# A vision-tower layer in float32: keys and half of the queries are projected first, then the scores begin; values and the other queries are spread over the first three attention units

### What does this kernel compute?

```python
h = tok_ref(log_dt, Lambda, x, 1024)            # (32, 128, 1024), state-space kernel: the prelude
h = concatenate([cls_tok, h], axis=1)           # 129 tokens
n = layernorm(h)
q = n @ wq.T  # 32 heads of 32;   k, v = n @ wk.T, n @ wv.T  # 8 heads of 32
q, k = rope(q), rope(k)
scores = q @ k.T / sqrt(32), causal
attn = softmax(scores);  out = attn @ v
h = h + out @ wo.T
h = h + layernorm(h) @ (sum_k alphas_k * bases_k).T
```

### What does the change do?

The list of steps is put in another order. The key row of the class token and the keys come first, from panel 1, whose low half gets a semaphore of its own (`key_panel_low`); values now follow query blocks 0 to 3, two ahead of the first scores and two in unit 0. Query blocks 4 to 7 move into units 0 to 2 (one, two, one). In those three units a unit's scores are all taken at its start, and the exponentials get places of their own. The splits of panels 5 to 8 move with them, and the two buffer places of the value and the key panel are swapped for the panels that follow. From unit 3 on the output projections are moved by a few slots. No arithmetic is added or left out.

```diff
-    s = [("ns", 2), ("n", 2), ("ns", 3), ("cv",), ("n", 3)] + x(2) + [("kp", 0)] + x(3) + [("kp", 1)]
-    s += [("split", 2), ("v", 0), ("cvt",), ("v", 1), ("low", 2), ("ck",)]
-    s += [("v", 2), ("ckt",), ("v", 3), ("split", 3), ("low", 3), ("k", 0)]
-    s += [("split", 4), ("k", 1)]
-    s += [("low", 4), ("split", 5)]
-    s += [("q", 0), ("low", 5), ("q", 1), ("split", 6), ("q", 2), ("low", 6), ("q", 3)]
-    s += [("split", 7), ("q", 4), ("sums", 6), ("low", 7)]
+    s = [("ns", 2), ("n", 2), ("ns", 3), ("ck",), ("kp", 0), ("n", 3)] + x(2) + [("kp", 1)] + x(3) + [("split", 2)]
+    s += [("cv",), ("ckt",), ("cvt",), ("low", 2), ("k", 0), ("split", 3), ("k", 1), ("q", 0), ("low", 3), ("q", 1)]
+    s += [("split", 4), ("q", 2), ("low", 4), ("q", 3), ("v", 0), ("v", 1)]
...
     fill = {
-        (0, 1): [("q", 5)], (0, 2): [("sums", 7)], (0, 3): [("split", 8)],
-        (1, 1): [("q", 6), ("low", 8)], (1, 2): [("sums", 8)], (1, 3): [("oc", 0)],
-        (2, 0): [("q", 7)], (2, 1): [("oc", 1)], (2, 2): [("split", 9)], (2, 3): [("low", 9), ("oc", 2)],
-        (3, 0): o(0, 0, 0), (3, 1): o(0, 0, 1) + [("sums", 9)], (3, 2): o(0, 0, 2), (3, 3): o(0, 0, 3) + o(1, 0, 0),
...
+        (0, 0): [("v", 2), ("sums", 6)], (0, 1): [("v", 3), ("split", 5)], (0, 2): [("low", 5), ("q", 4)],
+        (1, 0): [("split", 6)], (1, 1): [("low", 6), ("q", 5)], (1, 2): [("split", 7), ("sums", 7), ("q", 6)], (1, 3): [("low", 7)],
+        (2, 1): [("q", 7)], (2, 2): [("split", 8), ("oc", 0), ("sums", 8)], (2, 3): [("oc", 1)],
+        (3, 0): o(0, 0, 0) + [("low", 8)], (3, 1): o(0, 0, 1), (3, 2): [("split", 9), ("oc", 2)],
+        (3, 3): o(0, 0, 2) + [("low", 9), ("sums", 9)],
...
+    first_exponentials = {
+        (0, 0): (0,), (0, 1): (1,), (0, 2): (2,), (0, 3): (3,), (1, 0): (), (1, 1): (0, 1), (1, 2): (2, 3), (1, 3): (),
+        (2, 0): (), (2, 1): (0, 1), (2, 2): (2,), (2, 3): (3,), (3, 0): (),
     }
...
+            if u < FIRST_UNITS or (u == FIRST_UNITS and j == 0):
+                exponentials = [("ex", u, k) for k in first_exponentials[u, j]]
...
+            if u < FIRST_UNITS:
+                s += [("sc", u, k) for k in range(4)] if j == 0 else []
+                s += turns + (exponentials if j < 3 else [])
...
 def place_of(panel):
-    return panel % RING if panel < F_PANEL else RING if panel == F_PANEL else (panel - 1) % RING
+    if panel < RING or panel == F_PANEL:
+        return min(panel, RING)
+    place = panel % RING if panel < F_PANEL else (panel - 1) % RING
+    return {0: 1, 1: 0}.get(place, place)
...
-                    pe.wait_ge(split_low, panel + 1)
+                    if panel == K_PANEL:
+                        pe.wait_ge(mem["key_panel_low"], 1)
+                    else:
+                        pe.wait_ge(split_low, panel + 1)
```

More of the change, by code:

```diff
@@ L258, in prelude @@
         low_ready = sem("p_low_ready")
-        p1_low = sem("p_second_panel_low")
-        mem["tokens_multiplied"], mem["tokens_evicted"], mem["early_low"], mem["rows_turned"] = multiplied, evicted, low_ready, turned
+        key_low = sem("p_key_panel_low")
+        mem["tokens_multiplied"], mem["tokens_evicted"], mem["early_low"], mem["rows_turned"], mem["key_panel_low"] = (
+            multiplied, evicted, low_ready, turned, key_low)
         def tile_parts(t, half):
@@ L417, in _ @@
             pool.wait_ge(mem["split_high"], 2)
-            pool.wait_ge(p1_low, 1)
+            pool.wait_ge(key_low, 1)
             G_.tensor_tensor(mem["w0"][:, 1].rearrange("p i n -> p (i n)"), mem["stage"][0][:],
@@ L666, in _ @@
                                     mem["w1"][:, 0].rearrange("p i n -> p (i n)").bitcast(F32),
-                                    ALU.subtract).then_inc(p1_low, 1)
+                                    ALU.subtract).then_inc(key_low, 1)
                 if i == LOW_AFTER:
@@ L745 @@
 UNITS = len(UNIT)
+FIRST_UNITS = 3
 KEY_PARTS = (slice(0, 2), slice(2, 4))
@@ L780, in schedule @@
-        (2, 0): [("q", 7)], (2, 1): [("oc", 1)], (2, 2): [("split", 9)], (2, 3): [("low", 9), ("oc", 2)],
-        (3, 0): o(0, 0, 0), (3, 1): o(0, 0, 1) + [("sums", 9)], (3, 2): o(0, 0, 2), (3, 3): o(0, 0, 3) + o(1, 0, 0),
-        (4, 0): [("oc", 3)], (4, 1): o(1, 0, 1), (4, 2): o(1, 0, 2) + [("ms", CLS)], (4, 3): o(1, 0, 3) + o(2, 0, 0) + [("m", CLS)],
-        (5, 0): y(CLS)[:1], (5, 1): o(2, 0, 1), (5, 2): y(CLS)[1:] + o(2, 0, 2), (5, 3): o(2, 0, 3) + o(0, 1, 0),
-        (6, 1): o(0, 1, 1), (6, 2): o(0, 1, 2), (6, 3): o(0, 1, 3) + [("ms", 0)] + o(1, 1, 0),
@@ L785, in schedule @@
-        (7, 0): [("m", 0)], (7, 1): o(1, 1, 1), (7, 2): o(1, 1, 2) + y(0)[:1], (7, 3): o(1, 1, 3) + [("ms", 1)] + o(2, 1, 0),
-        (8, 0): y(0)[1:] + [("m", 1)], (8, 1): o(2, 1, 1) + [("split", 10), ("low", 10)] + y(1)[:1],
+        (0, 0): [("v", 2), ("sums", 6)], (0, 1): [("v", 3), ("split", 5)], (0, 2): [("low", 5), ("q", 4)],
+        (1, 0): [("split", 6)], (1, 1): [("low", 6), ("q", 5)], (1, 2): [("split", 7), ("sums", 7), ("q", 6)], (1, 3): [("low", 7)],
+        (2, 1): [("q", 7)], (2, 2): [("split", 8), ("oc", 0), ("sums", 8)], (2, 3): [("oc", 1)],
@@ new lines, in schedule @@
+        (3, 0): o(0, 0, 0) + [("low", 8)], (3, 1): o(0, 0, 1), (3, 2): [("split", 9), ("oc", 2)],
+        (3, 3): o(0, 0, 2) + [("low", 9), ("sums", 9)],
+        (4, 0): o(0, 0, 3), (4, 1): o(1, 0, 0, 1), (4, 2): [("oc", 3)] + o(1, 0, 2) + [("ms", CLS)], (4, 3): o(1, 0, 3) + [("m", CLS)],
+        (5, 0): y(CLS)[:1] + o(2, 0, 0), (5, 1): o(2, 0, 1), (5, 2): y(CLS)[1:] + o(2, 0, 2), (5, 3): o(2, 0, 3),
+        (6, 0): o(0, 1, 0), (6, 1): o(0, 1, 1), (6, 2): o(0, 1, 2), (6, 3): o(0, 1, 3) + [("ms", 0)],
@@ L787, in schedule @@
+        (7, 0): o(1, 1, 0) + [("m", 0)], (7, 1): o(1, 1, 1), (7, 2): o(1, 1, 2) + y(0)[:1], (7, 3): o(1, 1, 3) + [("ms", 1)],
+        (8, 0): y(0)[1:] + o(2, 1, 0) + [("m", 1)], (8, 1): o(2, 1, 1) + [("split", 10), ("low", 10)] + y(1)[:1],
         (8, 2): o(2, 1, 2) + y(1)[1:], (8, 3): o(2, 1, 3) + [("ms", 2)] + o(3, 0, 0),
+    }
+    first_exponentials = {
+        (0, 0): (0,), (0, 1): (1,), (0, 2): (2,), (0, 3): (3,), (1, 0): (), (1, 1): (0, 1), (1, 2): (2, 3), (1, 3): (),
+        (2, 0): (), (2, 1): (0, 1), (2, 2): (2,), (2, 3): (3,), (3, 0): (),
@@ L792, in schedule @@
             exponentials = [("ex", quarter // 4, quarter % 4)] if 0 <= quarter < 4 * UNITS else []
+            if u < FIRST_UNITS or (u == FIRST_UNITS and j == 0):
+                exponentials = [("ex", u, k) for k in first_exponentials[u, j]]
             turns = [("t", u - 1, j)] if u >= 1 else []
             late = 1 if u == 2 else 0
-            if u < UNITS:
-                s += {0: [("sc", u, 0), ("sc", u, 1)], 1: [], 2: [("sc", u, 3)], 3: []}[j]
-            s += exponentials + turns if j == 0 else turns + exponentials
+            if u < FIRST_UNITS:
+                s += [("sc", u, k) for k in range(4)] if j == 0 else []
+                s += turns + (exponentials if j < 3 else [])
+            else:
+                if u < UNITS:
+                    s += {0: [("sc", u, 0), ("sc", u, 1)], 1: [], 2: [("sc", u, 3)], 3: []}[j]
+                s += exponentials + turns if j == 0 else turns + (exponentials if j < 3 else [])
             if u >= 2 and j == 0:
@@ L803, in schedule @@
                 s += [("on", u - 1), ("rb", u - 1)]
-            if u < UNITS and j == 1:
+            if FIRST_UNITS <= u < UNITS and j == 1:
                 s += [("sc", u, 2)]
@@ L811, in schedule @@
                 s += [("a", u - 1), ("ac", u - 1)]
+            if j == 3:
+                s += exponentials
             s += fill.get((u, j), [])
@@ L823, in banks_of @@
 def banks_of(seq):
-    attention = range(seq.index(("q", 4)), len(seq) - [step[0] for step in seq][::-1].index("pv"))
+    attention = range(seq.index(("v", 0)), len(seq) - [step[0] for step in seq][::-1].index("pv"))
     bank, before, latest, turn = {}, {}, {}, 0
@@ L1328, in item @@
                 elif kind in ("cv", "ck"):
-                    if kind == "cv":
+                    if kind == "ck":
                         pe.wait_ge(mem["early_low"], 2)
@@ L1371, in _ @@
                 elif kind == "kp":
-                    pe.wait_ge(split_low, K_PANEL + 1)
+                    pe.wait_ge(mem["key_panel_low"], 1)
                     pe.wait_ge(mem["early_low"], 6)
```

### What does the profiler show before the change?

One profiled execution on the slowest core, in us unless ns is written; L12 is line 12 of the kernel. 1 busy time (PEld: TensorE's weight loads), 2 busy tenths in 40 slices (PEclk: granted clock), 3 DMA queues, 4 the chain that ended last, 5 costly groups with the idle time before them and its releaser, 6 DMA issues.

```text
span 339.3 us, 7669 instructions; the slowest of 8 cores (332.9 to 339.3 us)
## 1 busy us (share of the span) xinstructions
PE 270.7 (80%) x3084; PEld 242.0 (71%) x3084; DVE 213.3 (63%) x371; ACT 164.2 (48%) x446; POOL 156.6 (46%) x129
## 2 busy tenths in 40 slices
PE   0026667648599999998367979998889899999996
PEld 0026567647499998886245748788778689999996
DVE  1999988999752466639515479697788575531111
ACT  2986727356715022233265398789679726030000
POOL 3496799899700028377903557200000252950000
PEclk9998779787879999999559979999999999999999
DMA  6906989754591297300330210300000030411111
GB/s 198 360 20 249 352 258 306 211 173 112 124 261 50 98 228 297 124 0 2 125 124 0 81 44 3 125 2 2 0 3 3 0 120 6 156 47 35 48 46 48
DMA packets 17203, 37.66 MB, mean 111 GB/s; under 512 B 9840, under 2 KB 12432, under 8 KB 13840
## 3 DMA queue, kind: packets, MB, share of 16 engines
q1 hardware_dynamic: 15872, 28.76, 27.7%
q0 software_dynamic: 1152, 8.39, 7.0%
q10 hardware_dynamic: 144, 0.02, 0.0%
HBM read 24.57 MB, written 8.40 MB: 97 GB/s over the span
## 4 chain that ended last, share of the span: by engine, by line
PE 60%; POOL 14%; DVE 9%; issue 7%; ACT 6%; DMA 3%; DVEq 0%; POOLq 0%; ACTq 0%; SPq 0%
PE pI L1295 30%; PE pS L1295 16%; POOL work L413 4%; POOL work L414 4%; PE pT L1397 3%; PE pO L1414 2%; PE pS L1386 2%; DMA logdt<-in_log_dt 2%; DMA stage<-in_panels 2%; PE pW L696 2%; ACT pr L1123 1%; POOL rs L1075 1%; PE pW L716 1%; POOL wsum L1053 1%; POOL phase L391 1%
## 5 line engine op out<-in xcount | busy, mean ns | idle before, releaser
L1123 ACT ACTIVATE pr<-pr,top 128x128 f32<-128x128 f32 x128 | 49.6, 395 | 7.0 <-DVE top L1241 7.0
L696 PE MATMUL pW<-pick,base 128*128 128x32 bf16 x768 | 21.2, 185 | 29.7 <-POOL pick L367 23.0
L1075 POOL TENSOR_TENSOR rs<-rs,rope 128x512 f32<-128x512 f32 x10 | 20.7, 2068 | 48.6 <-DVE KT L1193 25.4
L696 PEld LDWEIGHTS pW<-pick,base 128*128 128x128 bf16 x768 | 20.6, 102 | 30.0 <-POOL pick L367 23.0
L1295 PE MATMUL pI<-w,th 128*128 128x256 f32 x176 | 33.6, 290 | 1.3 <-DVE x L1280 1.0
L1280 DVE TENSOR_TENSOR x<-pI,x 128x256 f32<-128x256 f32 x37 | 15.6, 420 | 30.4 <-PE pI L1295 30.3
L716 PE MATMUL pW<-work 128*64 128x64 f32 x512 | 22.4, 249 | 14.7 <-POOL work L413 4.4
L716 PEld LDWEIGHTS pW<-work 128*64 128x64 f32 x512 | 20.2, 162 | 16.7 <-issue 9.9
L1397 PE MATMUL pT<-ident,pr 128*128 128x128 f32 x128 | 20.9, 287 | 12.3 <-ACT pt L1135 11.9
L1135 ACT ACTIVATE pt<-pT 128x512 f32<-128x512 f32 x32 | 18.8, 589 | 24.2 <-PE pT L1397 17.4
L1295 PEld LDWEIGHTS pI<-w,th 128*128 128x128 f32 x176 | 27.2, 191 | 2.2 <-DVE x L1280 1.7
(11 more groups left out here) (237 smaller groups left out, 817.9 us busy)
## 6 DMA issues: line engine op xcount, KB each, us to landing
stage<-in_panels SPq DMA_DIRECT2D x10, 1024.0 KB, 7.1
base<-in_bases POOLq DMA_DIRECT2D x8, 1024.0 KB, 7.4
wf<-wfs SPq DMA_DIRECT2D x4, 1024.0 KB, 8.4
stage<-wf SPq DMA_DIRECT2D x4, 1024.0 KB, 4.9
x<-x_tok SPq DMA_DIRECT2D x4, 512.0 KB, 12.0
out_tokens<-x SPq DMA_DIRECT2D x16, 128.0 KB, 1.9
x_tok<-xk SPq DMA_DIRECT2D x10, 128.0 KB, 3.6
wfs<-x_tok SPq DMA_DIRECT2D x2, 512.0 KB, 4.5
```

Of the source, the lines that this page charges most:

```text
L696: last = nc.tensor.matmul(pW[n % 2 if n < LATE else 1][:, i, OB * b:OB * (b + 1)], base[n % NBASE][:, b, P * i:P * (i + 1)], pick[:, NPART ...
L1075: nc.gpsimd.tensor_tensor(both(rs[r % 2][:]), both(rs[r % 2][:]), sin, ALU.mult).then_inc(sin_done, 1)
L1123: last = nc.scalar.activation(v, v, ACT.Exp, scale=-1.0, bias=top[par][:, 4 * j + m:4 * j + m + 1], accum_out=sums[par][:, 4 * j + m:4 * j ...
```

### What were the times without the change?

| | |
|---|---|
| median of 3 runs | 340.91 us (339.5 to 341.61) |
| profiled execution, its own time | 341.11 us |
| its span, slowest core (all cores) | 339.3 us (332.9 to 339.3) |
| TensorE busy | 270.7 us, 80% |
| VectorE busy | 213.3 us, 63% |
| ScalarE busy | 164.2 us, 48% |
| GpSimd busy | 156.6 us, 46% |
| granted TensorE clock, mean, slowest core | 0.925 |

### What happened to the run time?

The kernel now needs 4.1% less time.

| | before | after |
|---|---|---|
| median of the runs | 340.9 us | 327.37 us |
| ratio, 95% interval | | 0.9586 [0.9523, 0.9649] |
| span of the profiled execution, slowest core | 339.3 us | 323.3 us |
| TensorE busy | 270.7 us, 80% | 266.2 us, 82% |

In this document medians are over all executions and ratios leave out disturbed ones, which are some per cent longer: here one of four (337.82 us; the median of the other three is 326.88 us), in run 6 three of ten (341.20 us without them), in run 7 one of four (338.77 us), in run 2 one of four (338.51 us).

What follows compares the result with a forecast made beforehand. The prediction took TensorE to bound the kernel from 93 us on, except from 160 to 200 us. From 340.9 us it took 17 us of gain and added 4 us of new waits: 328 us, range 323 to 335.

Steps and rivals of the forecast that it cites:

- What bounds the stretch: TensorE bounds the kernel from 93 us on, except 160 to 200 us, where it is busy 26.3 of 40 us.
- The cause: At 160 to 200 us, GpSimd's order delays panel 8's load, ScalarE waits, transposes wait; little exponential-free matrix work is left.
- The bound of the gain, 17 us: At most 17 us to win at 160 to 200 us: 13.7 us of idleness plus the low clock's cost.
- The term for the low clock: Slower products around the idle stretch: about 2 us on a query block, perhaps 1 us on smaller work.
- New waits of 4 us: 4 us lost in the first three units, where ScalarE is nearly as loaded as TensorE, and in unit 3.
- Scores 11 us earlier: First scores come about 11 us earlier, as four value products and one more query block move behind them.
- The way to the other side: Fixed ScalarE and VectorE orders stall TensorE 4 to 6 us per unit; about 342 us; within 1% had chance 0.06.

Runs made afterwards that it cites:

- run 6: The kernel before with the split of panel 8 moved to unit 1 and query block 4 alone behind the first scores; 342.05 us, ratio 0.9995.
- run 7: The kernel after with the splits of panels 7 and 8 moved right behind the split of panel 6, at the start of unit 1; 339.05 us, ratio 0.9872.
- run 2: The kernel before with GpSimd's sum of panel 6 ahead of the rotary passes of query block 4; 338.52 us, ratio 0.9904.

### Why was the prediction right?

The forecast was 328 us, and the kernel takes 327.37 us. Point by point:

**What bounds the stretch: right.** It was said that TensorE is the limit except between 160 and 200 us, where it stood idle for 13.7 us, and that the clock fell there. As a mean over the cores the first three attention units held 13.8 us of idle time; after the change 2.4 us, and on the slowest core the granted clock from 150 to 200 us is 1.00 where it had been 0.59 and 0.56 for 20 us.

**The cause: right in both halves, and both are needed.** The main cause of the gain is that TensorE no longer stands idle in the first three attention units, for two reasons that work together. First, ScalarE no longer stands, with exponentials behind it, before a weight panel whose load is still under way (6.2 us of waiting before, after which TensorE stood still for 7.39 us). Moving that one split in the old kernel gave 334.0 us against 341.99 us, ratio 0.978. In the new kernel its load is early enough: moved up into unit 1 the split still met a landed panel, and the kernel took 327.57 us. Second, 11.2 us of matrix products that need no exponentials (two value blocks, a query block) now lie in these units. Putting them back ahead of the scores in the new kernel, with no wait for the panel, gave 337.6 us, ratio 0.988; putting back the two value blocks alone gave 330.72 us. Neither replaces the other: with all the fill work in place, but ScalarE made to wait 8.0 us for the panel, the kernel took 339.05 us, ratio 0.987. That TensorE was held up by the load, and the load by GpSimd's order (the sum over panel 6 behind rotary passes), also showed: with the sum first, ScalarE's wait fell from 6.2 to 1.3 us, and that kernel took 338.52 us. One more part of the change, the new places of scores and exponentials, was not tested by itself: ScalarE's first exponential now starts 2.6 us after the first scores, where it started 5.0 us after them (means over the cores).

**The bound of the gain, 17 us: too small by 2 us.** It was 13.7 us of idleness and 3 us for the low clock. Measured in units 0 to 2: 13.8 us of idle time, of which 11.4 us went, and the same products 5.0 us shorter, so the whole that could be won there was 18.8 us. The term for the low clock was undersized: beside the query block, 7.81 us against 5.46 us, the scores of a unit took 2.09 us at the low clock against 1.17 us. The Trainium skill, in TensorE: Matmul & The Clock Gate, Part 1, says that idleness puts the array's clock from 2.4 to 1.2 GHz and activity brings it back; the traces agree, with a granted clock of 0.59 and 0.56 and a query block of 24 products at 7.81 us around the idle stretch, and 1.00 and 5.46 us where nothing stood idle.

**New waits of 4 us: right in place, too small by 2 us.** It was said that they would come in the three units and in unit 3, which gets the split of panel 9. Units 0 to 2 kept 2.4 us of the idle time, and from unit 3 to the end 3.5 us are new (138.8 us against 135.3 us), 5.9 us together. The largest single wait is behind the split of panel 9, as was said: ScalarE does that split behind exponentials, GpSimd, which waited 3.62 us for it, then takes 4.96 us for the low half, and TensorE waits 2.89 us for that. The reason given, that ScalarE is nearly as loaded as TensorE, was too strong: from 150 to 180 us it was busy for 21.0 us and TensorE for 28.4 us.

**That 328 us came so close is partly luck.** Both terms were about 2 us too small, one on each side of the sum, and cancel: 18.8 - 5.9 us, with 0.5 us more won ahead of the scores than the products that moved, are the 13.4 us that the kernel became shorter from the start of the transformer on, against the 13 us of the forecast.

**Scores 11 us earlier: 11.7 us** from the start of the transformer. The first scores stand at 139.78 us in the slowest core, 152.88 us before; the rest of that difference is an earlier start of the transformer by 1.6 us in the mean of the profiled executions, which was not forecast and is not known to be an effect of the change.

**The way to the other side** (ScalarE's and VectorE's fixed orders make TensorE wait in each unit, about 342 us) did not happen, but waits of this kind are real in a neighbouring order: the old kernel with that split moved and query block 4 alone put behind the first scores took 342.05 us, ratio 0.9995. TensorE then waited 6.04 us for GpSimd's passes over query block 3, and ScalarE 15.1 us for VectorE. The change avoids both: two value blocks, which need no rotary pass, lie between query block 3 and the scores, and all four score quarters of a unit come ahead of its fill work in VectorE's order.

### What carries over to other kernels?

When every engine walks one list in order, idle time of the busiest engine often has two conditions at once: something slow stands in another engine's order ahead of work that is free to run, and too little independent work lies behind the dependency. Price each both ways, alone and as the last one missing: here the total was 14 us, taking away the wait alone gave 8 us, and in the finished kernel the missing fill work cost 10 us and a wait of 8 us put back cost 12 us. What a part is worth depends on whether the other is in place. Fill work must also suit the engines behind it: here a query block put behind the scores, with nothing between the last block ahead and the scores to cover its passes on GpSimd, won nothing.

### What did the runs show of the hardware?

GpSimd's rotary pass over 128x512 took 1.30 us alone and 3.24 us beside a VectorE subtraction of the panels' halves, which takes 2.28 us; both in the kernel after, first GpSimd's timeline, then VectorE's:

```profile
130.05 3.24 POOL L1089 TENSOR_TENSOR rs<-rs,rope 128x512 f32<-128x512 f32 x1 [2.78 <-DVE rs L1203]
...
135.50 1.30 POOL L1089 TENSOR_TENSOR rs<-rs,rope 128x512 f32<-128x512 f32 x1 [0.83 <-DVE rs L1203]
```

```profile
129.87 2.28 DVE L1228 TENSOR_TENSOR w<-stage,w 128x2048 fp32r<-128x2048 f32 x1
```

The slow pass ends 1.14 us after the subtraction does (133.29 and 132.15 us), about its own length alone, as if it had first waited for it. The Trainium skill, in SBUF — State Buffer, section Who interferes with whom, says that a VectorE instruction with two inputs in SBUF contends with a GpSimd instruction that reads SBUF; these rows agree. It costs this kernel nothing at the first scores: GpSimd is idle for 0.83 us again before query block 3's pass, and it is done with that block at 138.16 us, while TensorE, busy with two value blocks (5.8 us), comes to the scores at 139.78 us.
